# Key projections' evacuation and weight splits ahead of P's splits in each head's last tile

**Trace summary.** The page is one execution under the profiler, slowest core; times in us unless marked ns, Lnnn a source line. Parts: engine busy times, 40 slices in busy tenths (PEclk is TensorE's granted clock), DMA queues, the critical chain, the costliest instruction groups (busy, mean ns, idle before and its releaser), DMA issues.

```text
span 1823.8 us, 29365 instructions
## 1 busy us (share of the span) xinstructions
PE 1794.9 (98%) x10272; PEld 1582.9 (87%) x10272; DVE 1112.3 (61%) x2318; ACT 854.3 (47%) x1411; POOL 983.8 (54%) x762
## 2 busy tenths in 40 slices
PE   8999889999999999999999999999999999999998
PEld 7987779888998889988899888988889888898887
DVE  6888855555555655556554555555555556546667
ACT  5655454444454445444454444544445444544433
POOL 6888764544644555444554555644455455554443
PEclk9999999999999999999999999999999999999999
DMA  7888875666656666466665666656655566655664
GB/s 251 246 255 269 249 215 155 191 193 195 174 160 184 192 195 188 141 198 195 189 188 144 199 188 191 182 156 201 192 177 175 162 199 197 185 160 172 175 174 139
DMA packets 186995, 345.97 MB, mean 190 GB/s; under 512 B 39392, under 2 KB 96736, under 8 KB 170464
## 3 DMA queue, kind: packets, MB, share of 16 engines
q10 hardware_dynamic: 92032, 200.59, 35.2%
q1 hardware_dynamic: 94816, 143.50, 28.7%
HBM read 190.84 MB, written 18.87 MB: 115 GB/s over the span
## 4 chain that ended last, share of the span: by engine, by line
PE 85%; SPq 2%; DVE 2%; DMA 1%; issue 1%; POOL 0%; ACT 0%; ACTq 0%; DVEq 0%
PE bank L401 33%; PE y_bank L417 22%; PE bank L366 18%; PE y_bank L425 12%; SPq L305 2%; DMA p_turned<-blocks 1%; DVE blocks L666 1%; POOL p_split L483 0%; DVE y_acc L754 0%; ACTq L579 0%; PE bank L386 0%; ACT m_sb L570 0%; DVE zero_mark L702 0%; DVE small L673 0%; DVE t_p L643 0%
## 5 line engine op out<-in xcount | busy, mean ns | idle before, releaser
L483 POOL TENSOR_TENSOR p_split<-p_turned,p_split 128x512 fp32r<-128x512 f32 x510 | 649.7, 1302 | 563.1 <-ACT p_split L551 562.8
L401 PE MATMUL bank<-k_split,q_split 128*128 128x512 f32 x3072 | 789.3, 392 | 2.0 <-DVE small L643 2.0
L401 PEld LDWEIGHTS bank<-k_split,q_split 128*128 128x128 f32 x3072 | 557.2, 189 | 104.4 <-DVE small L643 3.3
L417 PE MATMUL y_bank<-v_split,p_split 128*128 128x512 f32 x2048 | 547.2, 390 | 2.4 <-ACT p_split L551 2.4
L643 DVE CUSTOM_DVE_ANT_0 t_p<-bank,m_sb 128x512 f32<-128x512 f32 x512 | 351.6, 687 | 207.2 <-PE bank L401 178.6
L417 PEld LDWEIGHTS y_bank<-v_split,p_split 128*128 128x128 f32 x2048 | 384.3, 188 | 84.5 <-ACT p_split L551 3.7
L542 ACT ACTIVATE t_p<-t_p,small 128x2048 f32<-128x2048 f32 x128 | 257.3, 2010 | 353.7 <-DVE small L655 349.4
L472 POOL TENSOR_TENSOR w_slot<-raw_w,w_slot 128x512 fp32r<-128x512 f32 x192 | 249.6, 1301 | 233.8 <-ACT w_slot L522 230.6
L551 ACT ACTIVATE p_split<-p_turned 128x512 fp32r<-128x512 f32 x512 | 288.8, 621 | 113.3 <-DMA p_turned<-blocks 109.0
L666 DVE STREAM_TRANSPOSE blocks<-t_p 128x2048 f32<-128x2048 f32 x128 | 295.8, 2311 | 61.2 <-ACT t_p L542 45.3
L366 PE MATMUL bank<-x_t,w_slot 128*128 128x256 f32 x2304 | 307.8, 285 | 11.9 <-issue 7.8
(11 more groups left out here) (44 smaller groups left out, 634.8 us busy)
## 6 DMA issues: line engine op xcount, KB each, us to landing
m_sb<-m_dram ACTq DMA_DIRECT2D x112, 1024.0 KB, 5.3
p_turned<-blocks SPq DMA_DIRECT2D x1532, 64.0 KB, 2.2
p_turned<-blocks ACTq DMA_DIRECT2D x516, 64.0 KB, 2.7
blocks<-in_adj_dram SPq DMA_DIRECT2D x64, 256.0 KB, 4.0
raw_w<-in_L_gnn_Wv_dram ACTq DMA_DIRECT2D x64, 256.0 KB, 3.5
m_dram<-m_sb SPq DMA_DIRECT2D x16, 1024.0 KB, 6.5
raw_w<-in_L_gnn_Wq_dram ACTq DMA_DIRECT2D x63, 256.0 KB, 3.4
raw_w<-in_L_gnn_Wk_dram ACTq DMA_DIRECT2D x61, 256.0 KB, 3.9
```

Of the source, the lines that this page charges most:

```text
L401: mm = nc.tensor.matmul(dst[:], q[:, a, k, f * P:(f + 1) * P], k_split[:, kk, k, b * BANK:(b + 1) * BANK], start=(i == 0), stop=(i == len( ...
L417: nc.tensor.matmul(y[:], p_split[tau % 2][:, HI, j * P:(j + 1) * P], v_split[:, j].rearrange("p s d -> p (s d)"), start=(j == 0), stop=False)
L483: nc.gpsimd.tensor_tensor(lo, p_turned[:, i * BANK:(i + 1) * BANK].rearrange("p (j b) -> p j b", b=QUAD), hi.bitcast(F32), ALU.subtract).t ...
```

**Old kernel.**

| | before |
|---|---|
| median of 3 runs | 1822.61 us (1822.05 to 1825.81) |
| the profiled execution's own time | 1825.55 us |
| span of its trace | 1823.8 us |
| TensorE matmuls (PE) busy | 1794.9 us, 98% |
| VectorE (DVE) busy | 1112.3 us, 61% |
| GpSimd (POOL) busy | 983.8 us, 54% |
| ScalarE (ACT) busy | 854.3 us, 47% |
| chain of waits: share of PE | 85% |

**Computes.**

```python
q = (x @ Wq).reshape(h, n, d)          # a plain reshape: head hd holds 256 rows of x @ Wq
k = (x @ Wk).reshape(h, n, d)
v = (x @ Wv).reshape(h, n, d)
a = jnp.einsum('hnd,hmd->hnm', q, k) * d ** (-0.5)
a = a + adj + adj
a = jnp.where(adj == 0.0, -1000000.0, a)
a = jnp.where(adj == 0.0, 0.0, jax.nn.softmax(a, axis=-1))
out = jnp.einsum('hnm,hmd->hnd', a, v).transpose(1, 0, 2).reshape(n, h * d)
y = x + out @ Wout
return (y - mean(y)) / sqrt(var(y) + 1e-05)
```

**Modification.** In tile 15 of every head but the last, ScalarE and GpSimd take the work that banks 0 and 1 bring from the key projections ahead of `hi_p` and `lo_p` of the same bank; in all other tiles, and in banks 2 and 3, the order is as it was. TensorE's, VectorE's and SyncE's programs stay the same. In bank 0 that work is the evacuation of one key block, the load of a weight block and the split of a weight block; in bank 1 it is two of each.

```diff
--- before.py
+++ after.py
@@ -194,6 +194,9 @@
                     yield "q", h + 1, 0
                 for c in NEXT_K.get((t, b), ()):
                     yield "k", h + 1, c
+
+        def keys_due(tau):
+            return tau % TILES == TILES - 1 and tau < ALL - 1
 
         START = (("k", 0, 0), ("k", 0, 1), ("q", 0, 0), ("k", 0, 2), ("k", 0, 3))
         in_order(("x", 0))
@@ -497,6 +500,9 @@
                 for tau in range(ALL + LAG):
                     t = tau % TILES
                     for b in range(BANKS):
+                        if keys_due(tau) and b < 2:
+                            for key in due(tau, b):
+                                lo_w(w_order[key] + 3)
                         if 2 <= tau < ALL + 2 and b < 2:
                             lo_p(tau - 2, 2 * b)
                             if tau < ALL + 1:
@@ -578,6 +584,13 @@
                     for j in range(moved_by_sync(tau), QUADS):
                         act.dma_start(p_turned[quad(j), i * BANK:(i + 1) * BANK],
                                       turned_place(tau)[quad(i), j * BANK:(j + 1) * BANK]).then_inc(shuffled[i], 16)
+
+                def projected_of(tau, b):
+                    for key in due(tau, b):
+                        hi_of(key)
+                        if key in w_order:
+                            load_w(w_order[key] + SLOTS)
+                            hi_w(w_order[key] + 3)
 
                 load_w(0)
                 hi_w(1)
@@ -596,16 +609,15 @@
                     if TILES <= tau + 1 < ALL:
                         load_m(tau + 1)
                     for b in range(BANKS):
+                        if keys_due(tau) and b < 2:
+                            projected_of(tau, b)
                         if 2 <= tau < ALL + 2 and b < 2:
                             hi_p(tau - 2, 2 * b)
                             hi_p(tau - 2, 2 * b + 1)
                         if tau + 1 < TILES and b:
                             scale_mark(t + 1, b)
-                        for key in due(tau, b):
-                            hi_of(key)
-                            if key in w_order:
-                                load_w(w_order[key] + SLOTS)
-                                hi_w(w_order[key] + 3)
+                        if not (keys_due(tau) and b < 2):
+                            projected_of(tau, b)
                         if tau == ALL and b == 1:
                             sqrt_of(0, NORM_PARTS[0])
                         if 1 <= tau <= ALL and b == 2:
```

**After the run.** The kernel with the change takes 1822.05 us (median of 22 runs, 1817.83 to 1824.23), the kernel before 1824.62 us in the 22 runs beside it (1822.05 to 1826.96). The ratio is estimated from all the runs and is not the quotient of the two medians, which lie 2.57 us apart. The profiled execution took 1822.77 us, with a span of 1821.0 us against 1823.8 us.

A forecast was written before the change was run, and what follows sets the result against it. TensorE was taken to set the time; 2.0 us from an earlier weight split at head 0, plus 1.2 to 1.6 us if the clock held, gave 2.0 to 3.6 us, middle 3.0: 1819.6 us, range 1817.6 to 1822.6 us.

The forecast's parts named there:

- Six of seven boundaries give nothing, as TensorE is never idle there: Last tiles of heads 1 to 6: TensorE has no gap to close; P's low parts end some 6 us later, harmlessly.
- TensorE goes on 2.0 us earlier at head 0, after 3.1 us of idle time: Before bank 1's second key projection, an earlier weight split cuts TensorE's idle time from 5.07 to 3.1 us.
- An idle stretch of 3.1 us may leave the clock at full speed, worth 1.2 to 1.6 us more: Head 0's boundary: the shorter idle stretch no longer lets TensorE's clock fall; held a little more likely than not.
- The sum: 2.0 to 3.6 us, with 3.0 us as the middle: Whole gain, from head 0's boundary: 2.0 us earlier start plus possibly 1.2 to 1.6 us of clock, reaching the end.
- The time: 1819.6 us, at most 1822.6 us, and most likely within 0.2% of before: Whole kernel: 1819.6 us, range 1817.6 to 1822.6 us; chances 0.34 faster by over 0.2%, 0.61 within, 0.05 slower.
- The way to a slower time: P's later low parts cost about 1 us at each boundary: Seven boundaries: delayed shuffles, turn and scores make TensorE wait, giving about 1827.5 us; chance of slower 0.05.
- the likeliest class: Whole kernel's time within 0.2% of before, given a chance of 0.61.

**Why the prediction was right or wrong.**

**The main cause.** At the end of head 0 one weight split stood behind P's splits on ScalarE and on GpSimd, and the change takes it ahead of them. The six other places where it does the same were full already. TensorE stood still at the end of head 0 for 5.07 us ahead of bank 1's second key projection and stands still for 3.08 us with the change. Counted from the exponential on which both hang, bank 2's first key projection comes 1.92 us earlier (10.10 against 12.02 us), and all that follows is as long as before (1547.71 us in both). These 1.92 us are the part of the measured 2.9 us (1.8 to 4.0 us) whose cause is shown. With the new order in head 0's last tile alone the kernel had the whole gain, 0.9983; with it in the other six alone the stretch behind head 0 took 1547.72 us. With that weight split made one key earlier still, the idle stretch vanished and the ratio was 0.9962.

**Six of seven boundaries give nothing, as TensorE is never idle there.** Right. TensorE is busy for all 22.00 us of the stretch around head 1's last tile, before and after. P's low parts there end 12.76 us after the start of bank 0's key projection (463.30 - 450.54) instead of 6.93 us (460.29 - 453.36), 5.8 us later (forecast: about 6 us). That is 9.5 us before ScalarE splits the next blocks at 472.78 us (forecast: about 9 us).

**TensorE goes on 2.0 us earlier at head 0, after 3.1 us of idle time.** Right: 3.08 us of idle time, and 1.99 us from the exponential to the projection (6.70 - 4.71). With only GpSimd in the new order it was 0.94 us, so both engines' queues held the weight back. With only ScalarE in the new order there was no gain but a loss of 41.6 us, because the order of the two queues then disagrees. The prediction did not speak of that dependence.

**An idle stretch of 3.1 us may leave the clock at full speed, worth 1.2 to 1.6 us more.** This step failed; it was held to be a little more likely than not. These are the busy times and the granted clock of the kernel after, in stretches of 1 us; the clock is the third number from the end:

```profile
232.00:233.00 1.00, 1.00 (x9) 1.00 (x10) 1.00 (x3) 0.50 (x1) 1.00 (x1) 1.00 0.89 202
233.00:234.00 1.00, 1.00 (x6) 0.97 (x6) 0.97 (x4) 0.13 (x1) 1.00 (x2) 0.57 1.07 409
234.00:235.00 1.00, 1.00 (x4) 0.74 (x3) 1.00 (x4) 1.00 (x3) 1.00 (x2) 0.50 1.02 424
235.00:236.00 1.00, 1.00 (x4) 0.81 (x3) 0.67 (x2) 1.00 (x2) 1.00 (x2) 0.50 0.96 387
236.00:237.00 1.00, 1.00 (x4) 0.79 (x4) 0.57 (x1) 0.02 (x1) 1.00 (x2) 0.73 1.04 380
```

The clock fell to half about 1.2 us after TensorE had begun again, not before, so the projection ran fast and the scores behind it slowly: six matmuls of scores took 2.56 us from start to start (233.63 to 236.19), against 1.39 us at full clock (458.10 to 459.49 us in head 1). From the projection to bank 2's first it took 5.39 us, 5.32 us before, and 3.73 us at full clock in head 1's last tile. The 3.73 us come from TensorE's timeline there, after the change: 460.39 - 455.22 us, less half of the 2.88 us that the 24 matmuls of two projections take from start to start.

```profile
455.22 3.04 PE L369 MATMUL bank<-x_t,w_slot 128*128 128x256 f32 x24
458.10 1.55 PE L404 MATMUL bank<-k_split,q_split 128*128 128x512 f32 x6
459.49 1.07 PE L420 MATMUL y_bank<-v_split,p_split 128*128 128x512 f32 x4
460.39 3.04 PE L369 MATMUL bank<-x_t,w_slot 128*128 128x256 f32 x24
```

So the cost of the clock stayed whole, 1.66 us after and 1.59 us before. The clock fell in both other executions with an idle stretch of this length too: with the new order in head 0 alone (3.11 us) and with it in bank 0 alone (2.98 us) the six matmuls of scores took 2.54 and 2.55 us. Only when the idle stretch was gone altogether, with the weight one key earlier, did the clock stay at 1.00 there.

The Trainium skill, "TensorE: Matmul & The Clock Gate", section "Wait — 56ns, not 53.3ns?", gives 426.7 ns from start to start for back-to-back matmuls of 512 columns at 1.2 GHz and 215.7 ns at 2.4 GHz. The trace agrees at the low level, with 427 ns (2.56 us / 6); at the high level it shows 232 ns (1.39 us / 6), and the measurement decides.

**The sum: 2.0 to 3.6 us, with 3.0 us as the middle.** The term of the clock was mis-sized: in the traces it gave nothing, and the earlier weight split alone gives 1.9 us. The comparison gives 2.9 us (1.8 to 4.0 us), and its interval holds both 1.9 and 3.0 us. In the traces another 0.90 us lie ahead of the exponential, where the two kernels run the same program; nothing in the prediction explains them. That the measured gain came so close to the forecast middle is therefore luck, and no proof of the clock term.

**The time: 1819.6 us, at most 1822.6 us, and most likely within 0.2% of before.** The measured 1822.05 us lies in the range and near its upper end. Most of the 2.45 us between them is the level: the kernel before took 1824.62 us in the longer comparison and 1822.61 us in the three runs that the forecast started from. By the ratio, 0.9984, the change is a gain of 0.16%, inside the likeliest class, though the interval (0.9978 to 0.9990) reaches just past 0.2%.

**The way to a slower time: P's later low parts cost about 1 us at each boundary.** It did not come. It was near, though: with the new order in bank 0 alone, each of the six later boundaries lost 0.73 us, and the kernel was 2.2 us slower (0.5 to 3.8 us).

**What stays open.** The exponential of tile 14 starts at 228.10 us in the trace of before and at 225.12 to 227.65 us in the seven others. Six of the seven run the same program up to there. The measured ratios point the same way: each of the seven kernels came out 0.6 to 2.4 us faster than the stretches behind the exponential say. With the new order in heads 1 to 6 alone, for one, these stretches are 1.1 us longer than before (13.15 against 12.02 us), yet the kernel was 1.3 us faster by the ratio of 0.9993 (0.9984 to 1.0002). Whether the kernel before is slow ahead of the exponential, or its one trace shows less behind it than it mostly takes, is not settled with one trace of each. About 1 of the measured 2.9 us hangs on it.

Nor is the cost of the clock the same in each execution. With the new order in heads 1 to 6 alone, where head 0 has the old order, the way from bank 1's second key projection to bank 2's first took 6.46 us, against 5.32 us in the trace of before. So "it gave nothing" stands for these traces, and its mean over many executions is not known.

**What to carry to other kernels.**

Where several engines work through their queues in order, look for the one boundary at which the busiest engine really stands still, and ask in each queue what stands between the last shared event and the piece it waits for; the same reordering at places where it is already fed brings nothing. If one engine's piece waits for another's, change the order on both together: ScalarE's order alone cost 41.6 us here, and GpSimd's alone brought the projection forward by 0.94 us instead of 1.99 us. Do not count on a shorter idle stretch to save the clock: at head 0's end it fell in all three executions in which about 3 us were left, and stayed up in the one where that stretch was gone.

**What the runs showed that was not expected.**

**The clock does not follow the length of the idle stretch alone.** One projection in head 0, the one that waits for `x_t`, shows it. In the trace of before the projection that begins after 2.61 us of idle time at 215.19 us ran at full clock. In the trace with ScalarE's order alone the same projection came after 2.50 us and ran at half clock: its 12 matmuls took 2.89 us instead of 1.70 us. TensorE's timeline of that kernel:

```profile
213.66 2.89 PE L369 MATMUL bank<-x_t,w_slot 128*128 128x256 f32 x12 [2.50 <-DVE x_t L639]
```

With the weight one key earlier, it came after only 2.06 us, less than the 2.24 us in the trace of the change, which left the clock at full speed, and the clock fell all the same. The granted clock was 0.50 from 216 to 219 us. TensorE's timeline of that kernel:

```profile
214.82 2.30 PE L369 MATMUL bank<-x_t,w_slot 128*128 128x256 f32 x12 [2.06 <-DVE x_t L642]
```

The time at the low clock varies as well, as the 6.46 us and 5.32 us above show for the same work. What decides it is open.

**VectorE's busy time grew by 61 us at no cost.** It is 1173.3 us after the change and 1112.3 us before. One instruction on 128x1 elements, the first of `denominator`, takes 112.2 us in all, 876 ns each, against 51.6 us and 403 ns before. VectorE and GpSimd in the timeline of the kernel after, in head 1's last tile:

```profile
453.37 1.29 POOL L475 TENSOR_TENSOR w_slot<-raw_w,w_slot 128x512 fp32r<-128x512 f32 x1 [5.68 <-ACT w_slot L528]
...
453.55 1.12 DVE L685 SCALAR_TENSOR_TENSOR small<-small 128x1 f32<-128x1 f32 x1
```

The small instruction begins while GpSimd works and ends at 454.67 us, 0.01 us after GpSimd's does; its shortest is 214 ns. The Trainium skill, "SBUF — State Buffer", section "SBUF: two separate sides", says that a VectorE instruction with two inputs in SBUF and a GpSimd instruction that reads SBUF contend for a shared pair of ports, which the first to start holds for its whole instruction. This instruction has two such inputs (`floor_exp` and `row_sum`), and these rows agree with it. It is not the new order that makes the difference, as with the new order in head 0 alone the mean was 881 ns too; what made it 403 ns in the one trace of before is open. That the 61 us cost nothing is read from TensorE: the stretch behind head 0's boundary was 1547.71 us long in both.
